# Edge slots of an owner: bands of 24 plus 8 shared spare slots in place of bands of 32

## What was changed

Each band of 8 tiles gets 24 slots, and 8 spare slots follow that take the largest of the codes left in all four bands, so their work spans all 32 tiles; an owner has 104 slots in place of 128. The pieces are now band 0 (24 slots), the spares (8 slots, 32 tiles), band 1 (24), band 2 (24), and band 3 as 16 and 8. The work tiles become flat buffers. The refill places its 32 fresh codes in the same layout, after the second piece in place of the first.

```diff
--- before.py
+++ after.py
@@ -2720,7 +2720,7 @@
 
     HIDDEN, OUT, SLOTS = 4, 4, 3
     RUNS = B * E2
-    TO_START, TO_PACK, TO_BEND = 5, (10, 19, 27, 31, 32), (12, 21, 29, 32, 32)
+    TO_START, TO_PACK, TO_BEND = 5, (7, 11, 17, 24, 28, 31), (9, 13, 19, 26, 30, 32)
 
     def __init__(self, nc, k, c):
         self.nc, self.k = nc, k
@@ -2820,9 +2820,20 @@
 LIST = 8 * ROUNDS
 BANDS = 4
 BAND = MT // BANDS
-SLOTS = 32
-ALL = BANDS * SLOTS
-PIECES = ((0, 0, 32), (1, 32, 64), (2, 64, 96), (3, 96, 116), (3, 116, 128))
+SLOTS, SPARE, FRESH = 24, 8, 32
+BANDED = BANDS * SLOTS
+ALL = BANDED + SPARE
+EVERY = slice(0, MT)
+
+
+def tiles_of(g):
+
+    return slice(g * BAND, (g + 1) * BAND)
+
+
+PIECES = ((tiles_of(0), 0, 24), (EVERY, BANDED, ALL), (tiles_of(1), 24, 48), (tiles_of(2), 48, 72), (tiles_of(3), 72, 88),
+          (tiles_of(3), 88, 96))
+WORK = GH * max((tiles.stop - tiles.start) * (hi - lo) for tiles, lo, hi in PIECES)
 FEAT = GH + GH * GE + GH
 PIECE = EW // B
 CLASSES = 8
@@ -3096,6 +3107,8 @@
             take_largest(nc, link, banded[:, g], self.code[:, g * SLOTS:(g + 1) * SLOTS], SLOTS // 8)
             if g < BANDS - 1:
                 yield
+        take_largest(nc, link, banded[:].rearrange("p g n -> p (g n)"), self.code[:, BANDED:ALL], SPARE // 8)
+        yield
         dve.wait_ge(left, 1)
         count_left(nc, k, link, banded[:].rearrange("p g n -> p (g n)"), self.scratch[:, 0:BANDS * LIST])
         nc.vector.tensor_copy(self.scratch[:, 0:1], found[:, 0:1]).then_inc(left, 1)
@@ -3187,9 +3200,9 @@
             return c.enter_context(sbuf(nc, name, shape, dt))
 
         self.row, self.packed = sb("ti_row", [P, ALL, FEAT]), sb("ti_packed", [P, 2, FEAT, SLOTS])
-        self.hot = sb("ti_hot", [P, BAND, SLOTS])
-        self.z, self.p, self.y = (sb(f"ti_{n}", [P, GH, BAND, SLOTS]) for n in "zpy")
-        self.n = sb("ti_new", [P, 5, GH, BAND])
+        self.hot = sb("ti_hot", [P, WORK // GH])
+        self.z, self.p, self.y = (sb(f"ti_{n}", [P, WORK]) for n in "zpy")
+        self.n = sb("ti_new", [P, 5, GH * MT])
 
     def gather(self, pool, gathered):
 
@@ -3210,38 +3223,36 @@
             "p j f -> p f j")).then_inc(packed, 1)
 
     def exponents(self, act, i, shifted, exped):
-        _, lo, hi = PIECES[i]
+        tiles, lo, hi = PIECES[i]
+        rows = GH * (tiles.stop - tiles.start)
         act.wait_ge(shifted, i + 1)
-        self.nc.scalar.activation(self.n[:, 1], self.n[:, 1], ACT.Exp).then_inc(exped, 1)
-        self.nc.scalar.activation(self.flat(self.p, hi - lo), self.flat(self.z, hi - lo), ACT.Exp).then_inc(exped, 1)
-
-    @staticmethod
-    def flat(x, slots):
-        return x.rearrange("p h t j -> p (h t) j")[:, :, 0:slots]
+        self.nc.scalar.activation(self.n[:, 1, 0:rows], self.n[:, 1, 0:rows], ACT.Exp).then_inc(exped, 1)
+        self.nc.scalar.activation(self.p[:, 0:rows * (hi - lo)], self.z[:, 0:rows * (hi - lo)], ACT.Exp).then_inc(exped, 1)
 
     def band(self, dve, link, i, packed, shifted, exped, banded):
         nc, k, e, n = self.nc, self.k, self.e, self.n
-        g, lo, hi = PIECES[i]
-        slots = hi - lo
-        hot, z, p, y = self.hot[:, :, 0:slots], *(x[:, :, :, 0:slots] for x in (self.z, self.p, self.y))
+        tiles, lo, hi = PIECES[i]
+        slots, width = hi - lo, tiles.stop - tiles.start
+        hot = self.hot[:, 0:width * slots].rearrange("p (t j) -> p t j", j=slots)
+        z, p, y = (x[:, 0:GH * width * slots].rearrange("p (h t j) -> p h t j", h=GH, j=slots)
+                   for x in (self.z, self.p, self.y))
         tile, row = k.slot_tile[:, lo:hi], self.packed[:, i % 2, :, 0:slots]
-        tiles = slice(g * BAND, (g + 1) * BAND)
-        wide, whole = [P, BAND, slots], [P, GH, BAND, slots]
+        wide, whole = [P, width, slots], [P, GH, width, slots]
         link(nc.vector.tensor_tensor(hot, k.tiles[:, tiles].unsqueeze(2).broadcast_to(wide),
                                      tile.unsqueeze(1).broadcast_to(wide), ALU.is_equal))
 
         link(nc.vector.tensor_scalar(hot, hot, -NEG, NEG, ALU.mult, ALU.add))
         top, shift, a_dst, den = (x[:, :, tiles] for x in (k.top, k.shift, e.a_dst, k.den))
-        best, change, total, part, own = (n[:, x] for x in range(5))
+        best, change, total, part, own = (n[:, x, 0:GH * width].rearrange("p (h t) -> p h t", h=GH) for x in range(5))
         link(nc.vector.tensor_copy(own, a_dst))
 
         def flat(x):
             return x.rearrange("p h t -> p (h t)")
 
         def over_slots(x):
-            return flat(x).unsqueeze(2).broadcast_to([P, GH * BAND, slots])
-
-        z3, p3, y3 = (self.flat(x, slots) for x in (self.z, self.p, self.y))
+            return flat(x).unsqueeze(2).broadcast_to([P, GH * width, slots])
+
+        z3, p3, y3 = (x.rearrange("p h t j -> p (h t) j") for x in (z, p, y))
         dve.wait_ge(packed, i + 1)
         link(nc.vector.tensor_tensor(z, hot.unsqueeze(1).broadcast_to(whole),
                                      row[:, 0:GH].unsqueeze(2).broadcast_to(whole), ALU.add))
@@ -3284,7 +3295,8 @@
             return c.enter_context(sbuf(nc, name, shape, dt))
 
         self.pool, self.eight, self.drawn = sb("rf_pool", [P, POOL_COLUMNS + PIECE]), sb("rf_eight", [P, 8]), sb("rf_drawn", [P, P, 8])
-        self.fresh, self.code = sb("rf_fresh", [P, SLOTS]), sb("rf_code", [P, ALL])
+        self.fresh, self.code = sb("rf_fresh", [P, FRESH]), sb("rf_code", [P, ALL])
+        self.banded = sb("rf_banded", [P, BANDS, FRESH])
         self.f, self.whole = sb("rf_f", [P, 2, ALL]), sb("rf_whole", [P, 2, ALL], I32)
         self.slot_from, self.slot_tile = sb("rf_from", [P, ALL], I32), sb("rf_tile", [P, ALL])
         self.places = [(self.pool[:, 0:POOL_COLUMNS], k.left_dram[:, LEFT_CANDIDATES:LEFT]),
@@ -3325,7 +3337,9 @@
         link(nc.vector.tensor_reduce(self.fresh[:].rearrange("p (r e) -> p r e", e=8), self.drawn[:].rearrange(
             "p (a r) e -> p r e a", r=4), AX.X, ALU.add))
         for g in range(BANDS):
-            split_band(nc, k, link, self.fresh[:], g, self.code[:, g * SLOTS:(g + 1) * SLOTS])
+            split_band(nc, k, link, self.fresh[:], g, self.banded[:, g])
+            take_largest(nc, link, self.banded[:, g], self.code[:, g * SLOTS:(g + 1) * SLOTS], SLOTS // 8)
+        take_largest(nc, link, self.banded[:].rearrange("p g n -> p (g n)"), self.code[:, BANDED:ALL], SPARE // 8)
         decode(nc, k, link, self.code, self.f, self.whole, self.slot_from, self.slot_tile)
 
     def change_slots(self, link):
@@ -3411,7 +3425,7 @@
                                                         e.num[:, v, h], ALU.mult, ALU.add))
             for i in range(len(PIECES)):
                 t.band(dve, link, i, packed, shifted, exped, banded)
-                if i == 0:
+                if i == 1:
                     refill.place(dve, link, spread)
             refill.change_slots(link)
```

## The program it belongs to

```python
h = (x_flat @ W_gat).reshape(M, HEADS, NUM_EXPERTS)          # M = 4096, 4 heads, 4 experts
a_src, a_dst = (h * att_src).sum(-1), (h * att_dst).sum(-1)
e = leaky_relu(a_src[src] + a_dst[dst], negative_slope=0.2)    # 524288 edges and one loop a node
e_max = segment_max(e, dst); ee = exp(e - e_max[dst]); denom = segment_sum(ee, dst)
agg = segment_sum(h[src] * (ee / denom[dst])[:, :, None], dst)
...                                                            # layer norm, top 2 of 4 experts
out = sum_over_experts(gate[..., None] * (gelu(x @ W1[ei] + b1[ei]) @ W2[ei] + b2[ei]))
```

## Baseline

| what | us |
| --- | --- |
| median of three runs | 2422.49 |
| span of the profiled execution | 2431.6 |
| VectorE busy | 1573.1 (65%) |
| TensorE busy | 1910.8 (79%) |
| ScalarE busy | 1039.2 (43%) |
| GpSimd busy | 722.2 (30%) |
| indirect DMAs of the edge slots (L3198), 128 on GpSimd: busy, and idle before them | 130.6, 56.8 |

### Its profile

How to read it: one execution, slowest core, us unless ns; L and a number is a source line. 1 busy time by engine, 2 the same in 40 slices (tenths; PEclk the granted TensorE clock), 3 DMA queues, 4 the chain that set the end, 5 groups by cost and what they waited for, 6 DMA issues and landing times. The chain is left out here.

```text
span 2431.6 us, 27104 instructions
## 1 busy us (share of the span) xinstructions
PE 1910.8 (79%) x9142; PEld 903.0 (37%) x9142; DVE 1573.1 (65%) x3641; ACT 1039.2 (43%) x1727; POOL 722.2 (30%) x703
## 2 busy tenths in 40 slices
PE   2976986788599756779976888878878877988953
PEld 1323422332243233546643222322322324774533
DVE  4787777868686875555736575565566554545657
ACT  1433141233304215535542667656656563114534
POOL 3302600630170031024442312323313222116770
PEclk8988898889789878879997999999999986668986
DMA  6002100300120000021002111011101000005110
GB/s 197 1 21 62 40 2 25 78 18 20 30 72 1 21 8 1 1 92 31 1 30 65 42 32 39 31 29 27 42 17 51 3 5 15 1 1 113 10 9 35
DMA packets 55445, 80.18 MB, mean 33 GB/s; under 512 B 17249, under 2 KB 28503, under 8 KB 55072
## 3 DMA queue, kind: packets, MB, share of 16 engines
q1 hardware_dynamic: 44806, 69.14, 9.6%
q10 hardware_dynamic: 6426, 7.99, 1.5%
q0 software_dynamic: 4096, 1.58, 1.3%
HBM read 50.13 MB, written 24.68 MB: 31 GB/s over the span
## 5 line engine op out<-in xcount | busy, mean ns | idle before, releaser
L2475 DVE TENSOR_REDUCE f_half_max<-f_ring 128x1 f32<-128x512 f32 x512 | 334.0, 684 | 271.8 <-PE f_ring L2138 271.0
L2358 ACT ACTIVATE f_probs<-f_ST 128x512 f32<-128x512 f32 x512 | 292.8, 597 | 209.1 <-PE f_ST L2165 205.0
L2138 PE MATMUL f_ring<-f_stacks 96*128 96x512 bf16 x512 | 205.6, 402 | 53.1 <-DVE f_half_max L2475 26.1
L809 DVE TENSOR_REDUCE att_half_max<-att_ring 128x1 f32<-128x512 f32 x256 | 163.5, 685 | 88.7 <-PE att_ring L691 87.3
L2165 PE MATMUL f_ST<-f_stacks 99*128 99x512 bf16 x512 | 202.0, 400 | 11.8 <-ACT f_probs L2358 11.8
L792 ACT ACTIVATE att_probs<-att_ST 128x1024 f32<-128x1024 f32 x128 | 129.4, 1024 | 154.1 <-PE att_ST L716 153.9
L2182 PE MATMUL f_O<-f_probs,f_v_ext 128*32 128x512 f32 x1024 | 152.1, 669 | 0.1
L3198 POOL DMA_INDIRECT ti_row<-features,slot_from x128 | 130.6, 1020 | 56.8 <-issue 56.8
L2138 PEld LDWEIGHTS f_ring<-f_stacks 96*128 96x128 bf16 x512 | 50.5, 99 | 244.6 <-DVE f_half_max L2475 151.7
L734 PE MATMUL att_O<-att_probs,v_ext 128*64 128x512 f32 x512 | 134.5, 652 | 6.6 <-DVE att_den L828 6.6
L716 PE MATMUL att_ST<-stacks 96*128 96x512 bf16 (+1 forms) x512 | 136.4, 395 | 0.0
(11 more groups left out here) (594 smaller groups left out, 3688.5 us busy)
## 6 DMA issues: line engine op xcount, KB each, us to landing
f_stacks<-f_parts SPq DMA_DIRECT2D x192, 64.0 KB, 2.2
parts_dram<-l_parts SPq DMA_DIRECT2D x8, 768.0 KB, 3.6
stacks<-parts_dram SPq DMA_DIRECT2D x24, 256.0 KB, 9.7
stacks<-parts_dram ACTq DMA_DIRECT2D x24, 256.0 KB, 10.7
f_parts<-f_parts SPq DMA_DIRECT2D x8, 768.0 KB, 3.5
es_raw<-L_ffn_edge_index SPq DMA_DIRECT2D x8, 512.0 KB, 4.6
bm_mix<-mix SPq DMA_DIRECT2D x8, 512.0 KB, 9.7
xn_cm<-x SPq DMA_DIRECT2D x4, 512.0 KB, 3.5
```

What stands on the lines that cost most here:

```text
L809: nc.vector.tensor_reduce(half_max[:, h % 2, t, n:n + 1], ring[:, i % RING], AX.X, ALU.max, negate=True).then_inc(reduced, 1)
L2138: nc.tensor.matmul(ring[:, i % RING], f.stacks[0:STACK, 0, at, t * P:(t + 1) * P], f.stacks[0:STACK, 1, at, n * BANK:(n + 1) * BANK], star ...
L2358: nc.scalar.activation(f.probs[:, s % PROBS, n * BANK:(n + 1) * BANK], ST[:, i % HALVES], ACT.Exp).then_inc(probs_ready, 1)
L2475: nc.vector.tensor_reduce(f.half_max[:, h % 2, t, n:n + 1], ring[:, i % RING], AX.X, ALU.max, negate=True).then_inc(reduced, 1)
```

## On the chip

Run time went down by 0.54%.

The changed kernel took 2415.6 us (median of 8 runs, 2405.6 to 2420.7), the kernel before beside it 2425.2 us (8 runs, 2422.5 to 2435.3). The ratio is 0.9946, with a 95% interval of 0.9927 to 0.9964: 9 to 18 us less, where 28 were forecast (the two medians by themselves are 9.6 us, or 0.40%, apart). 2415.6 lies above the range of 2387 to 2403.

A forecast was written before the change was run, and what follows sets the result against it. The prediction took GpSimd's indirect DMAs to bound the slot stage, with VectorE the next limit; the stage would end near 2355 instead of 2383 us, so 2422.5 - 28 = 2394.5 us, predicted as 2395, range 2387 to 2403.

The forecast's parts named there:

- the DMAs bound the stage and that 24 of them are worth 31.8 us: Slot stage: GpSimd's indirect DMAs start one every 1.326 us; removing 24 takes 31.8 us off that path.
- VectorE's work would be the next limit: Slot stage: VectorE's work hardly shrinks and takes near 118 us, from about 2231 to near 2350 us.
- the refill pass: Slot stage, VectorE: the refill pass was put at about 10 us within the 118 us.
- earlier ones may hold ScalarE, and so TensorE, back by some microseconds; I add 5: Slot stage: exponentials in ScalarE's order may delay ScalarE and TensorE; 5 us added, stage ending near 2355 us.
- the start: Slot stage: VectorE can start when 24 slots have landed and are packed, at about 2231 us.
- The way to end slower: An owner has more than 8 codes beyond its bands' 24, the stage repeats, time above 5500 us; slower given 0.03.
- faster by over 0.5%: Whole kernel: the outcome of a gain above 0.5%, given a chance of 0.93.

The follow-up runs named there:

- the new order and the long pass: Only the two lists of places in ScalarE's order altered against the changed kernel, its sorting refill pass kept: 2403.2 us, ratio 0.9908.

## Review

### Why the prediction was wrong: right mechanism, waits sized at less than half

The main cause of the small gain: taking 24 of 128 indirect DMAs away freed 31 us on GpSimd, and the slot stage, from its first indirect DMA to VectorE's last copies, became only 14.2 us shorter (172.8 us against 187.0). VectorE, which had waited for slots before, now had a backlog, and ScalarE, whose instructions stand in one fixed order between the experts' activations and the slots' packs and exponentials, waited for it. ScalarE then came late to a pack that VectorE needed, and VectorE stood still for 9.65 us. With nothing changed but the two lists of places in ScalarE's order, the stage fell to 161.4 us and the kernel from 2415.6 to 2403.2 us.

- The forecast that the DMAs bound the stage and that 24 of them are worth 31.8 us was right. Their starts now span 137.2 us instead of 168.4. With the folding of the spares left out the stage took 155.8 us, 31.2 less than before, though it is partly luck that this is the same number: in that run the last slots lay packed 5.9 us before VectorE took them up.
- The forecast that VectorE's work would be the next limit, at 118 us, was nearly right. Measured by piece (a piece is a band's slots or the spares), without waits for packs and with only the usual ones for exponentials: band 0 19.4 us, spares 24.8, refill pass 13.5, band 1 19.4, band 2 19.2 (31.4 less the 12.2 us below), band 3 15.2 and 11.7, in sum 123. The one term off is the refill pass, guessed at 10; it had been 6.6 us before. With a pass that doesn't sort, 7.3 us long, the changed kernel took 2401.7 us, and the stage fell by 10.7 us for 6.3 us of work less.
- The step that failed: "earlier ones may hold ScalarE, and so TensorE, back by some microseconds; I add 5". It named the right mechanism and gave it a round number. ScalarE stood 6.8 us for the spares' exponentials and 11.6 us for band 1's, TensorE then stalled for 3.2 and 7.6 us, and ran its next matmuls at about half speed. Between the packs of band 1 and band 2 ScalarE serves seven of the 32 equal steps of the experts ("halves", 4.45 us of TensorE each): 31.2 us became 43.1. So band 2, whose data were there about 108 us after the first indirect DMA, was packed 123.3 us after it. VectorE lost 9.65 us in front of it and 2.5 us more at its exponential: 12.2 us in place of 5. The two lists could have been laid beside the forecast of VectorE's pieces, and an estimate from the trace of before gives the wait: ScalarE had served five halves there at 2217.8 us, and the 14 more that stand before band 1's exponentials end at 2280 at 4.45 us each; VectorE was forecast to begin band 1 at 2231 + 19 + 25 + 10 = 2285, and a band of 24 slots needs 7 us up to its exponentials (7.1 in the changed kernel). That is 12 us of waiting for ScalarE.
- Adding up: the stage was forecast to end at 2355 - 2196 = 159 us and took 172.8. Of the 13.8 us between, 7.2 are waits beyond the 5 allowed (12.2 - 5), and 3.5 the refill pass; the other 3 are the start: band 0's slots could be packed only 36.5 us after the first indirect DMA, and VectorE took them up at 38.2, where the forecast had 35.
- The whole kernel's ratio, 0.9946 (0.9927 to 0.9964), is 9 to 18 us, in which the stage's 14.2 lies. The medians' 9.6 us isn't explained more closely: the part ahead of the stage scatters by 18 us from one execution to another (the stage began between 2183.3 and 2201.4 us). The last stage did not change much: 46.0 us against 45.2, from its first VectorE operation to the end of the span.
- The way to end slower, a repeated stage for an owner with too few spare slots, did not happen: 104 indirect DMAs were issued once.
- Whether "faster by over 0.5%" came true isn't settled: the ratio says 0.54%, the two medians are 0.40% apart, and the interval holds 0.5%. A second set of runs gave 0.9937 (0.9910 to 0.9963). That the kernel is faster is clear.

What stays open is the last few microseconds. With the unsorted refill pass and the places in ScalarE's order fitted to it the stage took 159.5 us, not the 156 to 158 expected, and with the spares first and an early start of VectorE 161.6 instead of 155. Two bounds lie close together there. Band 2 was packed as soon as its data came, 109 us after the first indirect DMA, and VectorE needed 48 to 51 us from there, waits for exponentials included. But with the fitted places VectorE also never stood for slots behind band 0, and was ready for band 2 only half a microsecond after its pack: its own work and its waits for exponentials (11.7 us, 4.0 more than with the new order and the long pass) fill the stage as well. With the spares first it did wait for band 2, 2.6 us. Which of the two would hold after a better order is not shown; no run brought band 2 in earlier, or took work from behind it, with all else the same. The unsorted pass with a poorer order had a longer stage (166.1 us) than either edit alone.

### What to carry to other kernels

When a change speeds up the supplier of a pipeline, lay out when each in-order engine in the middle will reach each of its waits, with the new times, before adding up the gain; here two lists of numbers held 11 of the 31 us that had been freed. An engine's added work is free while it waits anyway (8.1 us more in the kernel before cost nothing) and can cost more than itself once it doesn't (6.3 us less gave 10.7). Retune the places of a hand-made order after the durations around it change, and retune them from the profile of the kernel as it then is: with the shorter refill pass, an order that didn't fit it lost 4 us of the stage again (166.1 us against 162.1).

### What the runs showed of the hardware

A stall of TensorE can cost more than its length. Windows of the changed kernel (columns: stretch, its length, busy time and count of TensorE's matmuls, weight loads, VectorE, ScalarE, GpSimd, then TensorE's granted clock, DMA share and GB/s):

```profile
2268.00:2290.00 22.00, 22.00 (x115) 13.08 (x114) 20.07 (x70) 9.06 (x12) 17.03 (x17) 1.00 0.12 11
2290.00:2298.00 8.00, 0.84 (x8) 0.65 (x6) 6.56 (x14) 2.53 (x4) 6.27 (x6) 0.71 0.13 8
2298.00:2307.00 9.00, 8.54 (x23) 4.89 (x24) 8.55 (x14) 4.38 (x8) 6.87 (x8) 0.50 0.15 10
2307.00:2310.00 3.00, 3.00 (x12) 1.22 (x12) 1.56 (x6) 1.96 (x3) 2.37 (x3) 1.00 0.12 11
```

While TensorE stood still for 7.62 us, waiting for ScalarE, the granted clock fell, and for the 9 us after the stall it was 0.50, the 1.2 GHz level; then it was back at 1.00, which is 2.4 GHz. In those 9 us it did work that takes 1.88 + 0.82 + 2.05 us at the upper level in 3.78 + 1.46 + 3.68: about 4 us lost on top of 7.6. Behind the stall of 3.16 us four matmuls took 3.43 us in place of 1.88; with the short refill pass a stall of 1.37 us was followed by four in 1.98 us. The Trainium skill, "TensorE: Matmul & The Clock Gate", section "What's actually happening", gives these two levels for an idle and a busy array. The trace shows the same two levels, the lower one also while the array was busy, for 8.54 of the 9 us behind the stall.

ScalarE pays 1.28 us each time it turns from the experts' Gelu to the slots' exponentials, and again on the way back. Timeline of the changed kernel:

```profile
2282.58 1.28 ACT L3229 ACT_TABLE_LOAD   x1
2295.44 0.23 ACT L3229 ACTIVATE ti_new<-ti_new 128x32 f32<-128x32 f32 x1 [11.58 <-DVE ti_z L3268]
...
2296.42 1.28 ACT L2810 ACT_TABLE_LOAD   x1
```

The Trainium skill, "ScalarE: Activation LUTs", section "What ACT_TABLE_LOAD costs", states about 1283 ns, and the trace agrees. The same passage adds a drain of about 1380 ns to each switch, which this trace doesn't show: at band 2's exponentials the load began 0.02 us after the copy ahead of it had ended, and the exponential 0.01 us after the load. The load ahead of a wait is hidden in it. The one behind it (2296.42) came while TensorE stood still and put off its restart. Where ScalarE had time to spare it cost the experts nothing: around the load at 2327.95 us TensorE kept its pace of 4.45 us a half.
